# Idle bf16 matmuls between the stages of a Mamba, mixture-of-experts and attention kernel

## What was changed

A helper issues bf16 matmuls of the identity with itself into PSUM columns that nobody reads. They stand in TensorE's program at twelve places: five in prepare, one at the end of mamba, one at the start of the token stage of layer 0, one in the tail of layer 0's experts (three groups, each behind a wait), one at the end of the projections, and one each at the start and at the end of attention. Nothing is removed.

```diff
+def idle_products(nc, k, out, times):
+    for _ in range(times):
+        nc.tensor.matmul(out, k.IDB[:], k.IDB[:].unsqueeze(1).broadcast_to((P, out.shape[-1] // P, P)),
+                         start=True, stop=True)
...
@@ prepare @@
+            spare = ps[:, 3712:4096]
             pe.wait_ge(s_c, 16)
+            pe.wait_ge(s_link, 1)
+            idle_products(nc, k, spare, 40)
             pe.wait_ge(s_wa, 16)
             pe.wait_ge(s_link, 5)
...
+            idle_products(nc, k, spare, 12)
             pe.wait_ge(s_mkc, 2)
...
+            idle_products(nc, k, spare, 8)
             ahead(pe, s_tr + s_dt)
             with pe.Fori(0, turns) as j:
...
+            idle_products(nc, k, ps[:, 1536:2048], 20)
             pe.wait_ge(s_spd, 3)
...
+            idle_products(nc, k, ps[:, 1536:2048], 12)
             pe.wait_ge(s_parts, 1)
...
             last.then_inc(s_cumt, 1)
+            idle_products(nc, k, ps[:, 1536:2048], 5)
@@ mamba, end of TensorE's program @@
+            idle_products(nc, k, bank(0, 0), 10)
@@ ffn_tokens @@
+            if norm:
+                idle_products(nc, k, ps[:, 3584:4096], 10)
             for u in range(UNITS):
@@ experts, end of TensorE's program @@
+            if layer == 0:
+                for g in range(2, len(TAIL)):
+                    pe.wait_ge(s_var, g + 1)
+                    idle_products(nc, k, bank(7), 6)
@@ qkv, end of TensorE's program @@
+            idle_products(nc, k, bank(0, 0), 24)
@@ attention @@
             ahead(pe, s_pv, quads)
+            idle_products(nc, k, obank(), 8)
             for h in range(AH):
                 scores((0, 0, h, 0, True, h >= 4), None)
...
             stage(1, turns, 0, ahead=False, front=False)
+            idle_products(nc, k, obank(), 20)
```

## The computation

```python
# layer 0: Mamba block with a token memory, then a mixture of 8 experts (first choice) plus a shared expert
z, xBC, dt = split(rmsnorm(x) @ in_w.T)
xBC = silu(causal_conv(xBC)); dt = softplus(dt + dt_bias)
h = h * exp(dt * A) + dt * x B ;  y = C h + D x          # scan over 256 tokens
y = rmsnorm(y * silu(z)) @ out_w.T                       # then 50 tokens scored, kept, retrieved, gated in
t = layernorm(x) ; logits = t @ router_w                 # token stage
x = layernorm(2 x + shared(t) + gate * expert[argmax](t))
# layer 1: attention with 16 heads of width 8 and linear position biases, then 8 experts (two choices)
q, k, v = x @ W_qkv + b_qkv
x = layernorm(x + (softmax(q k^T / sqrt(8) + slope * distance) v) @ W_proj + b_proj)
logits = x @ router ; x = layernorm(x + shared(x) + gates * experts[top 2](x))
```

## Baseline

| what | value |
|---|---|
| median of 3 runs | 1087.91 us (1086.23 to 1090.69) |
| profiled execution | 1088.8 us, span 1085.9 us |
| PE (TensorE matmul) busy | 871.3 us, 80% |
| DVE (VectorE) / ACT (ScalarE) / POOL (GpSimd) busy | 720.2 / 503.7 / 478.6 us |
| mean granted TensorE clock | 0.888 of full speed |

### One profiled run, no edit

One profiled execution on the slowest core, in us unless ns is written; L12 is line 12 of the kernel. 1 busy time (PEld: TensorE's weight loads), 2 busy tenths in 40 slices (PEclk: granted clock), 3 DMA queues, 4 the chain that ended last, 5 costly groups with the idle time before them and its releaser, 6 DMA issues. The chain is left out here.

```text
span 1085.9 us, 25341 instructions
## 1 busy us (share of the span) xinstructions
PE 871.3 (80%) x8753; PEld 713.2 (66%) x8753; DVE 720.2 (66%) x1949; ACT 503.7 (46%) x1052; POOL 478.6 (44%) x666
## 2 busy tenths in 40 slices
PE   1779999999998689893457888888886977999930
PEld 0667888788875679893345555555553976999930
DVE  6358988989884654565576777777771176666535
ACT  0345454554541112562652666666665211666514
POOL 3102211122112237464435666676612067777763
PEclk9689999999995579997685999999999598999975
DMA  8060000000000001333345323322300012433515
GB/s 298 0 293 2 1 0 0 0 0 0 0 0 0 1 32 54 87 87 102 43 119 143 55 48 54 62 53 50 54 4 2 1 42 69 99 100 99 166 47 154
DMA packets 61913, 65.73 MB, mean 61 GB/s; under 512 B 12112, under 2 KB 53584, under 8 KB 60768
## 3 DMA queue, kind: packets, MB, share of 16 engines
q1 hardware_dynamic: 49120, 44.40, 15.4%
q0 software_dynamic: 12704, 20.11, 6.7%
HBM read 27.41 MB, written 24.03 MB: 47 GB/s over the span
## 5 line engine op out<-in xcount | busy, mean ns | idle before, releaser
L1747 DVE TENSOR_REDUCE attention_MXA<-ps 128x4 f32<-128x1024 f32 x128 | 154.9, 1222 | 54.1 <-PE ps L1901 53.7
L1814 ACT ACTIVATE XNT<-ps 128x512 f32<-128x512 f32 x256 | 140.7, 596 | 79.5 <-PE ps L1904 78.2
L1093 POOL DMA_INDIRECT by_token<-experts_ZS,experts_ID x117 | 113.5, 970 | 51.9 <-DVE experts_ZS L1227 32.7
L1087 POOL DMA_INDIRECT sorted<-experts_ZS,POS x96 | 94.0, 979 | 90.7 <-DVE POS L1165 62.0
L1365 PE MATMUL ps<-experts_XGT,experts_WC 128*128 128x128 f32 x936 | 125.2, 277 | 0.2 <-DVE experts_XGT L1214 0.2
L1578 POOL DMA_DIRECT2D ROWS<-QK x184 | 103.6, 566 | 44.6 <-POOLq L1440 18.0
L1892 PE MATMUL ps<-ROWS 50*128 50x256 bf16 x512 | 105.8, 286 | 15.2 <-PEq L1440 10.3
L1365 PEld LDWEIGHTS ps<-experts_XGT,experts_WC 128*128 128x128 f32 x936 | 115.2, 194 | 0.5 <-DVE experts_XGT L1214 0.5
L1896 PE MATMUL ps<-ROWS 53*128 53x256 bf16 x512 | 101.3, 275 | 1.6 <-DMA ROWS<-attention_MTA 0.9
L1901 PE MATMUL ps<-SI,DL 64*128 64x64 bf16 x1024 | 98.0, 196 | 0.0
L1904 PE MATMUL ps<-SI,DL 64*128 64x64 bf16 x1024 | 93.7, 190 | 0.0
(11 more groups left out here) (296 smaller groups left out, 2179.9 us busy)
## 6 DMA issues: line engine op xcount, KB each, us to landing
sorted<-Z SPq DMA_DIRECT2D x3, 2580.0 KB, 15.2
experts_XG<-sorted SPq DMA_DIRECT2D x117, 64.5 KB
ROWS<-QK SPq DMA_DIRECT2D x200, 32.0 KB
ROWS<-QK POOLq DMA_DIRECT2D x184, 32.0 KB, 2.3
W<-w SPq DMA_DIRECT2D x2, 2304.0 KB, 9.6
experts_ZS<-by_token SPq DMA_DIRECT2D x6, 512.0 KB, 5.4
WD<-wd SPq DMA_DIRECT2D x2, 1152.0 KB, 13.4
by_token<-experts_ZS,experts_ID POOLq DMA_INDIRECT x117, 2.3
```

Source lines behind the costliest of these rows:

```text
L1087: nc.gpsimd.indirect_dma_start(out=xs[c], out_offset=bass.IndirectOffsetOnAxis(ap=k.POS[:, c, n:n + 1], axis=0), in_=ZS[c][:, n], in_offse ...
L1093: nc.gpsimd.indirect_dma_start(out=ys[c], out_offset=bass.IndirectOffsetOnAxis(ap=ID[:, g:g + 1], axis=0), in_=OG[:, g % RING, 0:D], in_of ...
L1747: nc.vector.tensor_reduce(MX[:, p].rearrange("p t (b a) -> p b t a", b=2)[:, :, :, m], ps[:, 1024 * (m % 2):1024 * (m % 2) + 1024].rearran ...
L1814: nc.scalar.activation(PR[:, h // 4 % 2, other % 4], bank(1, h), ACT.Exp, scale=BASE[other % 2]).then_inc(s_ex, 1)
```

## A guess before measuring

TensorE at half clock was taken as the limit where the change acts. Gains of 12.5 us (2 in each token stage and prepare, projections 2.5, attention 2.5, mamba 1.5) less 1.5 left 11 us: 1077 us, range 1058 to 1086.

## On the chip

Change in run time: -0.43%.

The changed kernel took 1085.72 us (median of 20 runs, 1076.53 to 1092.29) against 1088.73 us for the kernel before (20 runs, 1086.23 to 1095.11). The ratio is 0.9957 with a 95% interval of 0.9937 to 0.9977, so it is 0.43% faster: about 5 us by the ratio, 3.0 us between the medians. A ratio compares the executions within 1.5% of their kernel's fastest, which are all of them for every kernel here but one, named where it comes. The executions also spread over 16 us where those of before spread over 9. The profiled one took 1090.17 us, one of the slower ones.

A forecast was written before the change was run, and what follows sets the result against it.

The forecast's parts named there:

- the clock falls again in the token stages: Both token stages: clock raised beforehand falls again after some 4 us, giving about 2 us back in each.
- 8.5 us for the other places: Half-clock stretches outside the token stages: prepare 2, mamba's start 1.5, projections 2.5 and attention's start 2.5 us back.
- prepare 2: Prepare: a raised clock falls again after some 4 us, giving about 2 us back.
- mamba's start 1.5: Start of mamba, at half clock before: 1.5 us back.
- the projections 2.5: Projections' start: 512-column products should begin at full clock, giving about 2.5 us.
- attention's start 2.5 us: Attention's start: half bound by VectorE, busy 2.95 of 3 us, so 2.5 us back.
- the wait of 10.3 us: TensorE's wait before attention, which the 24 and 8 idle products were said to fit.
- The take-off for products that outlast their wait: Idle products outlasting their wait, as prepare's 20 (up to 9.9 us in 5.1 us): 1.5 us off the gain.
- The chance of a stage that holds the clock: Token stages hold full clock, their 40 us shrinking by some 8 us each: about 1062 us, chance 0.3.
- its 1062 us: Forecast time if the token stages hold the full clock, each shrinking by some 8 us; chance 0.3.

## Looking back

### Why the prediction was wrong

The prediction was 1077 us, 11 us of gain. The measured ratio gives about 5 us, the medians (1088.73 and 1085.72 us) 3.0.

**The main cause of the outcome.** The gain comes from the two token stages, and there the raised clock survives only part of the stage. With just three of the twelve groups of idle products, those around the barriers ahead of the token stages, the kernel took 0.9955 of the time before (0.9936 to 0.9975), and with all twelve 0.9957 (0.9937 to 0.9977), so the other nine are worth nothing to within some 3 us. In the two traces of the changed kernel the token stage of layer 0 shrank from 21.4 to 19.4 us in both and that of layer 1 from 20.7 to 19.1 and 15.7 us, and the clock was back at half after 2.6 to 6.3 us in them. Layer 1's stage followed the time at full clock from trace to trace: 20.7, 19.1, 15.7 and 12.3 us with 0, 2.6, 6.3 and 10.2 us of it. Layer 0's gained 2.0 us for 6.2 us of full clock, as VectorE, busy 3.93 of 4 us, then paces its first half and TensorE is busy 3.35 of these 4. The products that bridge the barrier cost some of it: attention's 20 ran for 6.0 us, since the clock fell among them, and put off the next stage by 2.7 us.

**Right: the clock falls again in the token stages.** The prediction gave 2 us back in each stage, 4 together; the traces show 3.6 and 7.0 together, less those 2.7 us. That the first lies near the forecast is in part chance, as one stage gives more than the other and the gain differs from execution to execution. Its reason, that transposes and 8-column products do not hold the clock, was half right. In a gapless stretch appended to the kernel, 100 transposes ran at 1.00 throughout, 8-column products had it at 0.50 after some 4 us, and the two mixed as in the token stage after some 10 us.

**The step that failed: 8.5 us for the other places.** The sum counted a half-clock stretch as lost time wherever TensorE was busy in it, and gave prepare 2, mamba's start 1.5, the projections 2.5 and attention's start 2.5 us. The runs showed next to nothing there:

- Prepare did not get shorter but longer, 64.3 and 62.2 us to mamba's first product instead of 61.0. Of the first, 1.2 us lie in VectorE's waits for transfers, and 1.6 us in a clock that fell earlier among the tokens' transposes than before. Its 20 products of 6.89 us stood in a gap of 5.1 us and kept TensorE from an input that was ready:

```profile
48.89 6.89 PE L90 MATMUL ps<-IDB 128*128 128x512 bf16 x20
55.62 0.33 PE L321 MATMUL ps<-prepare_LA,C 128*128 128x64 f32 x2
```

  VectorE's copy of that input began at 53.84 us and takes 0.23 us, so 1.5 us went; the products behind it ran at full clock and returned about 1.0 us of it.
- Mamba's start gave at most 0.5 us: from its first product to the first token stage it is 300.8 us in both traces, 301.3 before.
- The projections did not begin at full clock throughout: it was at 0.50 for their first 3.2 us in the first trace and for 3.4 of their first 4.6 us in the second, against 6.1 us before. They ran faster on TensorE (first to last transpose 20.7 instead of 22.2 us), but they end when SyncE has issued its copies of queries and keys, one behind the other. These start when both VectorE's first result, which hangs on TensorE, and a transfer of rows are there, and the transfer came last already before, by 0.6 us; now it came last by 1.7 us, so the earlier result only waited longer. SyncE's queue before and after (start, length, what; below it the wait for that transfer, us in total, times, longest):

```profile
529.76 0.83 SPq L1444 DMA_DIRECT2D ROWS<-rows  x2
540.60 23.04 SPq L1578 DMA_DIRECT2D ROWS<-QK  x32
...
SPq L1578 <- DMA ROWS<-rows: 0.6, 1, 0.6
```

```profile
531.85 0.83 SPq L1466 DMA_DIRECT2D ROWS<-rows  x2
542.77 22.98 SPq L1601 DMA_DIRECT2D ROWS<-QK  x32
...
SPq L1601 <- DMA ROWS<-rows: 1.7, 1, 1.7
```

  From the stage's start to the end of the 32 copies it is 33.9 us in both.
- Attention began at half clock all the same. The prediction let the 24 products at the projections' end and the 8 at attention's start fit the wait of 10.3 us, though by its own 0.49 us each they come to 15.7 us. The 24 took 5.3 us; then TensorE waited 6.8 us, 2.5 us into which the clock fell, and the 8, which stand behind that wait and not in it, took 3.57 us at half clock. The first scores came 41.7 instead of 37.9 us after the projections' start, and 20 us later the difference was gone (57.8 against 57.9 us), taken up by slack: TensorE's waits for GpSimd's maxima fell from 3.7 to 1.1 us.

**The take-off for products that outlast their wait, 1.5 us,** was too small as a cost (2.7 us at attention's end, 3.6 us at its start, 1.5 us in prepare, of which slack took up the second), but it can't be booked on one side. With the long groups in prepare and at attention's start gone and the one at attention's end cut from 20 to 8, the kernel took 0.9995 of the time before: the whole gain was lost, and the token stage of layer 1 kept full clock for 1.1 us and took 20.3 us. As the kernel with three groups has none in prepare or at attention's start and keeps the gain, the loss goes with attention's end: products that outlast their wait there delay the stage, and with fewer of them, in the one trace of it, the stage lost its clock sooner.

**The chance of a stage that holds the clock** was put at 0.3 for both stages, with 8 us for each; its 1062 us does not follow from that, as 16 us in place of 4 us gives 1065. One execution with the barriers' products alone did hold it in layer 1 for nearly the whole stage, 12.3 instead of 20.7 us, which is the 8 us forecast for it. Layer 0 held it in no trace. How long a stage keeps the clock differs between executions of the same kernel; what decides it stays open.

### What to carry to other kernels

Ask of a half-clock stretch first whether TensorE sets the end of its stage: here only the two token stages did, and only they paid, the one that VectorE also paces less than the other. An idle product pays at the barrier ahead of such a stage (here with a pause of 1.3 us behind it; with 2.9 us the gain was gone), and the clock it buys must be kept by the stage's own work; products of 8 columns in a row did not keep it. Judge such a change by many executions and by the duration of the stage in several traces, since one trace can show either outcome.

### What the runs showed of the hardware

- A busy TensorE is no guarantee of its clock. Float32 products of 8 columns with a 128x128 weight each ran with no gap and had the granted clock at 0.50 for 15 us; float32 transposes and float32 products of 128 columns kept 1.00 for as long as they ran (11 and 13 us).
- What holds a clock need not raise it. One 512-column product in each unit held 1.00 for 17 us in the appended stretch and, in one trace of two, through layer 1's token stage, but in two traces the same product, or three of them, did not raise it in a token stage once it had fallen, for 18 to 26 us.
- The same kernel kept the clock for 2.6 us of layer 1's token stage in one execution and for 6.3 in another, and an execution's time follows: in the changed kernel's 20 those under 1080 us had a mean granted clock of 0.910 to 0.912, those over 1090 us 0.896 to 0.899. The Trainium skill ("TensorE: Matmul & The Clock Gate", Part 1: The HAM clock gate) says that the watch on TensorE's activity runs free of the kernel, so that the same kernel changes clock at other points from run to run. The traces agree (2.6 and 6.3 us); that it explains the whole spread was not shown.
- The clock that a trace grants before its first step is not to be trusted: the kernel before is shown at 1.00 from its start, but its 16 transposes from 27.2 to 30.5 us took 411 ns at the least, as at half clock, against 272 ns at the least in the changed kernel.
